# Initial loads and weight preparation as jobs of the static schedule

### Which function is being tuned?

```python
def fp4_quant_dequant(x):
    xb = x.reshape(shape[:-1] + (shape[-1] // 16, 16))
    scale = jnp.maximum(jnp.max(jnp.abs(xb), axis=-1, keepdims=True) / 6.0, 1e-12)
    xn = xb / scale
    return (_GRID[jnp.searchsorted(_MID, jnp.abs(xn))] * jnp.sign(xn) * scale).reshape(shape)

mod = (_silu(L0_c) @ L0_wmod).reshape(4, 6, 1, -1)
sa, ca, ga, sb, cb, gb = (mod[:, k] for k in range(6))
ga = (2 * (ga >= 0) - 1) * jnp.maximum(jnp.abs(ga), 0.25)        # gb alike
h = _layernorm(x) * (1 + ca) + sa
x = x + ga * attention0(h)          # q, k, v = h @ wq.T, ...; softmax over queries, triangular
h = _layernorm(x) * (1 + cb) + sb
x = x + gb * ffn(h)                 # fp4_linear with w_gate, w_up, w_down
# layer 2, modulated the same way: attention with 16 heads, then 16-head attention
# and 8 experts, 2 for each token
```

### What does the change do?

The prologue goes away as straight-line code. Its steps become jobs of a new lane: silu of c, the modulation matmuls in three pieces, the row arithmetic (done for four gates at once), the store, the fills, and the quantisation of each weight in three pieces with its turns. The loads stay ahead of the schedule, in a new order: x of batch 0, c and the modulation weights, then the rest. The first attention matmul waits for all weights, `round_a` of batch 0 for the quantisation in the order. The scheduler is given arrival times of the inputs. The temporaries of the quantisation move to another buffer, which the modulation rows use until they are stored. `WEIGHTS` and `TURN` get new values.

```diff
+def start_jobs():
+
+    jobs = [job("act", "cs", cost=0.3, kind="silu", after=[("wmod_in", 0)])]
+    for k in range(3):
+        jobs.append(job("pe", "modp", k, cost=4.0, after=[("cs",), ("wmod_in", k)], kind="f32", banks="pair"))
+        jobs.append(job("dve", "mod_out", k, cost=1.3, after=[("modp", k)], frees=("modp", k)))
+    jobs.append(job("dve", "mods", cost=7.0, after=[("mod_out", 2)]))
+    jobs.append(job("sp", "mod_store", cost=0.4, lag=2.2, after=[("mods",)]))
+    jobs.append(job("sp", "modc_in", 0, cost=0.4, lag=2.5, after=[("mod_store",), ("x_in", 0)]))
+    jobs.append(job("sp", "fills", cost=6.0, lag=14.0, after=[("modc_in", 0)]))
+    for m in range(3):
+        for k in range(3):
+            jobs.append(job("dve", "wquant", m, k, cost=(9.5, 4.9, 4.8)[k] * (1, 1, 0.72)[m],
+                            after=[("raw_in", m), ("mod_store",)]))
+        for c in range(2):
+            jobs.append(job("pe", "wturn", m, c, cost=1.3 if m < 2 else 1.6 - 0.8 * c, after=[("wquant", m, 2)], kind="f32", banks="pair"))
+            jobs.append(job("act", "wturn_out", m, c, cost=1.0 if m < 2 else 1.2 - 0.6 * c, after=[("wturn", m, c)], frees=("wturn", m, c)))
+    jobs.append(job("pe", "bturn", cost=0.2, after=[("weights_in",)], kind="f32", banks="side"))
+    jobs.append(job("dve", "bturn_out", cost=0.3, after=[("bturn",)], frees=("bturn",)))
+    return jobs
+
+
 def attention0_jobs(n):
...
-    jobs = [job("sp", "x_in", n, cost=0.8, lag=6.0, after=[("sums_out", n - 1, 3), ("alpha", n - 1, 3)] * (n > 0) + [("base_out", n - 3)] * (n > 2)
+    jobs = [job("sp", "x_in", n, cost=3.7, lag=3.0 if n else 2.2, after=[("mod_store",)] * (n == 0) + [("sums_out", n - 1, 3), ("alpha", n - 1, 3)] * (n > 0) + [("base_out", n - 3)] * (n > 2)
                 + [("values", 2 * GROUPS * (n - 2) + GROUPS - 1)] * (n > 1))]
...
-        jobs.append(job("dve", "stats1", n, half, cost=1.5 + 0.7 * half, after=[("x_in", n)]))
+        jobs.append(job("dve", "stats1", n, half, cost=1.5 + 0.7 * half, after=[("x_in", n) if n else ("x0_in",)]))
...
-            jobs.append(job("dve", "round_a", n, i // 2, cost=3.6, after=[("ln2", n, i)]))
+            jobs.append(job("dve", "round_a", n, i // 2, cost=3.6, after=[("ln2", n, i)] + [("wquant", 2, 2)] * (n == 0)))
...
-WEIGHTS = (0.8, 0.573, 1.261, 0.933, 1.25, 0.977, 0.586)
-TURN = {"pe": 13.0, "act": 3.0}
+WEIGHTS = (0.8, 0.602, 1.576, 0.933, 1.25, 0.858, 0.167, 0.664)
+TURN = {"pe": 10.0, "act": 10.0}
...
+INPUTS = {("x0_in",): 6.0, ("wmod_in", 0): 10.0, ("wmod_in", 1): 13.0, ("wmod_in", 2): 16.0, ("weights_in",): 34.0,
+          ("raw_in", 0): 22.0, ("raw_in", 1): 25.0, ("raw_in", 2): 28.0}
...
+    lanes.append(start_jobs())
...
+            sp.dma_start(x[0][:], A["x"][0].rearrange("(t p) d -> p t d", p=P)).then_inc(s_x, 16)
+            for L in range(2):
+                sp.dma_start(cT[:, L], A[f"cT{L}"].rearrange("(c p) b -> p c b", p=P)).then_inc(s_ct, 16)
+            for L in range(2):
+                for i in range(MP):
+                    sp.dma_start(wmod_piece(L * MP + i), A[f"wmod{L}"].rearrange("(c p) n -> p c n", p=P)[
+                        :, :, i * BANK:(i + 1) * BANK]).then_inc(s_wm[(L * MP + i) // 2], 16)
+            for i, name in enumerate(("alpha", "beta", "gamma")):
+                sp.dma_start(abg[:, i:i + 1], A[name].partition_broadcast(P)).then_inc(s_ct, 16)
+            for name, dst in (("wq", w0[:, 0]), ("wk", w0[:, 1]), ("wv", w0[:, 2])):
+                sp.dma_start(dst, A[name].rearrange("(c p) n -> p c n", p=P)).then_inc(s_w, 16)
...
-            for i, name in enumerate(("alpha", "beta", "gamma")):
-                sp.dma_start(abg[:, i:i + 1], A[name].partition_broadcast(P)).then_inc(s_w, 16)
-            for L in range(2):
-                sp.dma_start(cT[:, L], A[f"cT{L}"].rearrange("(c p) b -> p c b", p=P)).then_inc(s_w, 16)
-                for i in range(MP):
-                    sp.dma_start(wmod_piece(L * MP + i), A[f"wmod{L}"].rearrange("(c p) n -> p c n", p=P)[
-                        :, :, i * BANK:(i + 1) * BANK]).then_inc(s_w, 16)
             sp.dma_start(braw, A["b1"].rearrange("e (c p) -> (e c) p", p=P)).then_inc(s_braw, 16)
-            sp.wait_ge(s_modw, 1)
-            sp.dma_start(mod_d, mod_rows[0:B].rearrange("b m d -> b (m d)")).then_inc(s_mods, 16)
-            sp.wait_ge(s_mods, 16)
-            sp.wait_ge(s_wc, 3)
+            def mod_store():
+                sp.wait_ge(s_modw, 1)
+                sp.dma_start(mod_d, mod_rows[0:B].rearrange("b m d -> b (m d)")).then_inc(s_mods, 16)
...
+                else:
+                    sp.wait_ge(s_mods, 16)
+                    columns()
...
-            late_modulation(0)
-
-            sp_jobs = {"x_in": x_in, "modc_in": modc_in, "split_out": split_out, "base_out": base_out,
+            def fills():
+                sp.wait_ge(s_const, 1)
+                sp.wait_ge(s_marks, 1)
+                for e in range(NE):
+                    sp.dma_start(mt_d[e * REG:e * REG + B * T].rearrange("(p a) k -> p (a k)", p=P),
+                                 yT[:, 0:32 * MW]).then_inc(s_fill, 16)
+                sp.dma_start(mt_d[DUMMY:DUMMY + P], yT[:, 0:MW]).then_inc(s_fill, 16)
+                zeros = D // (HG * HD)
+                sp.dma_start(xs_d[DUMMY:DUMMY + P].rearrange("p (a d) -> p a d", d=HG * HD),
+                             zero[:].unsqueeze(1).broadcast_to([P, zeros, HG * HD])).then_inc(s_fill, 16)
+                sp.dma_start(acc_d[B * T:2 * B * T].rearrange("(p s) d -> p (s d)", p=P).rearrange("p (a d) -> p a d", d=HG * HD),
+                             zero[:].unsqueeze(1).broadcast_to([P, B * T // P * zeros, HG * HD])).then_inc(s_fill, 16)
+
+            sp_jobs = {"mod_store": mod_store, "fills": fills, "x_in": x_in, "modc_in": modc_in, "split_out": split_out, "base_out": base_out,
                        "stack": stack, "maxima": maxima, "w1_in": w1_in, "consts_in": consts_in,
                        "w2_in": w2_in, "x_get": x_get}
-            sp.wait_ge(s_const, 1)
-            sp.wait_ge(s_marks, 1)
-            for e in range(NE):
-                sp.dma_start(mt_d[e * REG:e * REG + B * T].rearrange("(p a) k -> p (a k)", p=P),
-                             yT[:, 0:32 * MW]).then_inc(s_fill, 16)
-            sp.dma_start(mt_d[DUMMY:DUMMY + P], yT[:, 0:MW]).then_inc(s_fill, 16)
-            zeros = D // (HG * HD)
-            sp.dma_start(xs_d[DUMMY:DUMMY + P].rearrange("p (a d) -> p a d", d=HG * HD),
-                         zero[:].unsqueeze(1).broadcast_to([P, zeros, HG * HD])).then_inc(s_fill, 16)
-            sp.dma_start(acc_d[B * T:2 * B * T].rearrange("(p s) d -> p (s d)", p=P).rearrange("p (a d) -> p a d", d=HG * HD),
-                         zero[:].unsqueeze(1).broadcast_to([P, B * T // P * zeros, HG * HD])).then_inc(s_fill, 16)
             run("sp", sp_jobs)
...
+            def wquant(m, k):
...
+                raw, tmp, c = blocks(raw_bufs[m]), blocks(quant_t), blocks(quant_c)
+                if k == 0:
+                    if m == 0:
+                        dve.wait_ge(s_mods, 16)
+                    dve.wait_ge(s_wld[m], 16)
+                    scales(raw, n, p)
+                    scaled(raw, tmp, n, p)
+                elif k == 1:
+                    rounded(tmp, c)
                     dve.drain()
+                else:
+                    dve.tensor_tensor(tmp, tmp, c, ALU.subtract)
                     dve.drain()
+                    dve.tensor_tensor(raw, tmp, spread(sc[0:p, 0:n], p, n), ALU.mult)
+                    dve.drain().then_inc(s_wq, 1)
+
+            def mod_out(k):
+                bank = filled(dve, "modp", k)
+                dve.tensor_copy(er_flat[0:B, 2 * k * BANK:2 * (k + 1) * BANK], bank2(bank)[0:B]).then_inc(s_read["dve"], 1)
+
+            def mods():
+                dve.drain()
+                halves = mod[0:B].rearrange("b l (s m) d -> b (l s) m d", m=MODS // 2)
+                one_plus, gates = halves[:, :, CA], halves[:, :, GA]
+                sign = ks[1][:].rearrange("p a g t -> p (a g t)").bitcast(F32)[0:B, 0:4 * D].rearrange("b (k d) -> b k d", d=D)
+                dve.tensor_scalar(one_plus, one_plus, 1.0, None, ALU.add)
+                dve.tensor_scalar(sign, gates, 0.0, 2.0, ALU.is_ge, ALU.mult)
+                dve.drain()
+                dve.scalar_tensor_tensor(out=gates, in0=sign, scalar=-1.0, in1=gates, op0=ALU.add, op1=ALU.mult)
+                dve.drain()
+                dve.tensor_scalar(gates, gates, 0.25, None, ALU.max)
+                dve.drain()
+                dve.scalar_tensor_tensor(out=gates, in0=sign, scalar=-1.0, in1=gates, op0=ALU.add, op1=ALU.mult)
+                dve.drain()
+                dve.wait_ge(s_ct, 16 * 5)
+                for i, k in enumerate((1, 0)):
+                    dve.tensor_scalar(mod_rows[0:B, 2 * MODS + i], mod[0:B, 1, GA], abg[0:B, k:k + 1], None, ALU.mult)
+                dve.wait_ge(s_const, 1)
```

(192 more changed lines are left out.)

7 lines of the change are left out of this document (removed).

### What does the profiler show before the change?

How to read it: one execution, slowest core, us unless ns; L and a number is a source line. 1 busy time by engine, 2 the same in 40 slices (tenths; PEclk the granted TensorE clock), 3 DMA queues, 4 the chain that set the end, 5 groups by cost and what they waited for, 6 DMA issues and landing times.

```text
span 3036.2 us, 47854 instructions
## 1 busy us (share of the span) xinstructions
PE 2540.8 (84%) x15323; PEld 1541.6 (51%) x15324; DVE 1749.0 (58%) x3374; ACT 1278.0 (42%) x2956; POOL 794.1 (26%) x906
## 2 busy tenths in 40 slices
PE   2465779988889998889999698998758997799997
PEld 1243544445444454544445354444333476799996
DVE  7015745677765568787655778678536543233332
ACT  0211144544455554336555344565434662233332
POOL 1102331124321023724011471222430026122221
PEclk9677989989899999899999799999878998899998
DMA  3400041101420110314110030331144344566665
GB/s 108 101 0 0 1 155 22 22 1 63 147 72 22 39 27 25 125 24 153 26 42 22 31 122 22 84 85 41 51 145 113 108 119 140 140 182 181 182 179 157
DMA packets 189692, 248.97 MB, mean 82 GB/s; under 512 B 51242, under 2 KB 149354, under 8 KB 189290
## 3 DMA queue, kind: packets, MB, share of 16 engines
q1 hardware_dynamic: 173758, 227.44, 25.3%
q0 software_dynamic: 15728, 18.92, 3.7%
HBM read 167.04 MB, written 82.67 MB: 82 GB/s over the span
## 4 chain that ended last, share of the span: by engine, by line
PE 53%; issue 17%; DVE 10%; POOLq 6%; POOL 4%; DMA 4%; ACT 3%; DVEq 2%; SPq 1%; ACTq 1%
PE ps L2309 8%; PE ps L2316 7%; PE ps L2287 7%; PE ps L2239 6%; PE ps L2269 6%; DVE mcol L1961 5%; PE ps L2139 4%; PE ps L2112 3%; PE ps L2155 2%; PE ps L2121 2%; PE ps L2165 2%; POOL xs_d L1281 2%; POOL mt_d L1282 2%; DMA ks<-parts_d 1%; PE ps L2183 1%
## 5 line engine op out<-in xcount | busy, mean ns | idle before, releaser
L1461 ACT ACTIVATE er<-ps 128x512 f32<-128x512 f32 (+3 forms) x1536 | 658.0, 494 | 586.6 <-PE ps L2273 299.6
L1961 DVE TENSOR_REDUCE mcol<-ps 128x1 f32<-128x768 f32 (+6 forms) x704 | 692.9, 1026 | 233.4 <-PE ps L2242 224.1
L2239 PE MATMUL ps<-ks,qs 96*128 96x512 bf16 (+3 forms) x1536 | 397.7, 342 | 77.5 <-DVE mcol L1961 53.8
L2269 PE MATMUL ps<-qs,ks 99*128 99x512 bf16 (+3 forms) x1536 | 429.4, 339 | 35.3 <-ACT er L1461 20.1
L2287 PE MATMUL ps<-er,vg 128*32 128x512 f32 (+3 forms) x3072 | 334.2, 513 | 17.4 <-POOLq L1226 14.0
L2309 PE MATMUL ps<-xgT,w1c 128*128 128x128 f32 x2272 | 272.1, 278 | 21.2 <-DVE yo L1930 17.5
L2309 PEld LDWEIGHTS ps<-xgT,w1c 128*128 128x128 f32 x2272 | 264.8, 195 | 23.0 <-issue 22.3
L2239 PEld LDWEIGHTS ps<-ks,qs 96*128 96x128 bf16 x1536 | 124.8, 100 | 288.2 <-DVE mcol L1961 174.9
L2316 PE MATMUL ps<-W2s,midT 128*128 x1136 | 260.9, 383 | 9.3 <-issue 3.8
L2269 PEld LDWEIGHTS ps<-qs,ks 99*128 99x128 bf16 x1536 | 146.5, 99 | 237.1 <-ACT er L1461 139.9
L2316 PEld LDWEIGHTS ps<-W2s,midT 128*128 128x128 f32 x1136 | 213.0, 192 | 38.3 <-issue 11.5
(11 more groups left out here) (308 smaller groups left out, 3614.4 us busy)
## 6 DMA issues: line engine op xcount, KB each, us to landing
w1c<-in_W SPq DMA_DIRECT2D x71, 1024.0 KB
parts_d<-split_p SPq DMA_DIRECT2D x64, 384.0 KB, 2.6
qs<-parts_d SPq DMA_DIRECT2D x64, 384.0 KB, 5.4
ks<-parts_d SPq DMA_DIRECT2D x64, 384.0 KB, 6.5
parts_d<-split_p SPq DMA_DIRECT2D x64, 256.0 KB, 2.8
xg<-xs_d SPq DMA_DIRECT2D x71, 128.0 KB
parts_d<-split_p SPq DMA_DIRECT2D x64, 128.0 KB, 2.8
W2s<-in_W SPq DMA_DIRECT2D x8, 1024.0 KB, 10.5
```

The lines of the kernel that those rows point to most:

```text
L1461: act.activation(er[:, piece % ER, off:], ps[:, bank, off:], ACT.Exp, scale=SCALE1).then_inc(s_read["act"], 1)
L1961: dve.reduce_max(units, part, AX.X, negate=True).then_inc(s_read["dve"], 1)
L2239: mm = pe.matmul(part, qs[slot][0:STACK, half, hh, qt % 4 * P:(qt % 4 + 1) * P], ks[slot][0:STACK, lo // BANK, hh, 0:n], start=True, stop= ...
L2269: mm = pe.matmul(ps[:, bank, off:], ks[slot][0:STACK + NPART, kt // 4, hh, kt % 4 * P:(kt % 4 + 1) * P], qs[slot][0:STACK + NPART, qc, hh, ...
```

### How long did it take before?

| | |
|---|---|
| time, median of 3 runs | 3041.08 us (3035.01 to 3043.44) |
| the profiled execution | 3037.94 us, span 3036.2 us |
| mean granted TensorE clock | 0.919 of full speed |
| busy share PE / DVE / ACT / POOL | 84% / 58% / 42% / 26% |
| chain that ended last | PE 53%, issue 17%, DVE 10% |
| TensorE busy in the first 125 us (25 us stretches) | 0.00, 6.10, 11.53, 2.45, 6.09 us |
| x of batch 0, from issue to landing | 24.6 us |
| constant fill of 4096 KB, from issue to landing | 21.4 us |

### What did the forecast say?

The prediction took the first 120 us to be bound by a serial prologue, not an engine. It summed 3041 - 70 (earlier start) + 8 (quantisation beside attention) = 2979 us, reordering counted as zero, range 2958 to 3002.

### What happened to the run time?

Change in run time: -1.5%.

| | median | ratio to before, 95% interval |
|---|---|---|
| before | 3039.86 us (3035.01 to 3043.44, 4 runs) | |
| after | 2992.55 us (2987.80 to 2996.26, 4 runs) | 0.9845 (0.9826 to 0.9863) |

The change takes 47 us off, 1.6%, and the interval is clear of no change. The profiled execution's span went from 3036.2 to 2985.7 us.

The account below looks back on a forecast made before the run.

Parts of the forecast that it names:

- A saving ahead of batch 0 shifts the whole program: Start to first attention matmuls of batch 0 (122.83 us): all later work needs that batch, so time saved ahead shifts nearly everything.
- The first attention matmul near 53 us, 70 us gained: Prologue: with quantisation, third weight's transposes and fills off the path, batch 0's attention matmuls start near 53 instead of 122.83 us.
- where 22 were estimated: Modulation in the prologue: first matmul to store, 25.2 us before, estimated at 22 with the fused row arithmetic.
- the loads were forecast for 20: Initial loads: x and modulation weights, about 4 MB at 200 GB/s, are in by about 20 us.
- the store was put at about 44 us: Store of the modulation rows: at about 44 us, where it was issued at 74.31 before.
- where 9 were estimated: Between modulation store and first attention matmuls: store, column loads and transposes take an estimated 9 us.
- The rounding costs 8 us beside the attention, because its pieces hold row maxima back: Batch 0 attention: of 44 us VectorE quantisation, some 30 fit before the first row maximum; pieces between maxima cost 8 us.
- 14 expected: Batch 0 attention: the remaining 14 us of quantisation fall between row maxima, which come every 9.6 us on the chain.
- The reordering of the later work is zero, give or take 12 us: Later stages: changed lane weights and table-switch prices reorder the whole rest, counted as zero, give or take 12 us.
- The way to slower that the prediction named: Later stages: new order feeds TensorE worse, costing more than the 62 us gained, ending near 3060 us; chance of slower 0.04.

### Why was the prediction right or wrong?

**The main cause** of the 47 us is the shorter start: with the initial loads reordered, the modulation computed first and the weights rounded beside the attention, the first attention matmul of batch 0 came at 50.61 us instead of 122.83. With this start alone, and every later job in the old order, the kernel took 2973.61 us, ratio 0.9791 to the kernel before (3036.85 us, timed beside it), against 0.9845 for the whole change; with the new order alone behind the old start it took 3055.64 us, ratio 1.0058. The start gains about 63 us and the new order gives some 16 to 19 back. The forecast of 2979 us had the start at 70 us less 8, close to the 63, and the order at nothing.

**A saving ahead of batch 0 shifts the whole program: right.** With the order of the later jobs unchanged, a lead of 62.0 us at the end of batch 0's attention was 65.4 us at the last scatter, 2800 us later. The Trainium skill (Perfetto Trace Analysis, Optimization Strategies) advises, when the matmul engine waits for others, to work on those that block the critical path; the traces agree: TensorE was busy for 26 of the first 125 us before, and 72 of them (7.72, 7.12, 24.39, 14.88 and 17.61 us in the five stretches of 25 us) after.

**The first attention matmul near 53 us, 70 us gained: right, 50.61 and 72.2, in part by luck.** Its terms were off in opposite directions. The modulation from first matmul to store took 19.7 us where 22 were estimated, and began at 17.28 us, when the loads were forecast for 20; the store was put at about 44 us, 2 more than these two add up to, and was issued at 37.00. From the store's issue to the first attention matmul it took 13.6 us where 9 were estimated: the store 3.4 us until it was seen, seven issues and loads up to 49.0 us, then the transposed rows. Both parts of the change count: with the rounding and the transposes put back ahead of the attention, and the rest of the change kept, that matmul came at 87.36 us and the kernel took 3016.51 us, ratio 0.9938.

**The rounding costs 8 us beside the attention, because its pieces hold row maxima back: the mechanism wrong, and the size too small.** The attention of batch 0 lost 11.9 us of the lead: 2.7 in its first 32 matmuls, which took 16.82 us instead of 14.11 at a granted clock of 0.83 instead of 0.98, and 9.2 after the first row maximum, 9.0 of them up to the fourth. About as much rounding fell there as forecast (15.3 us of VectorE work, 14 expected), but no row maximum waited for it: the first four began within 0.05 us of the end of their scores. With the rounding arithmetic left out, the stretch from the first to the fourth row maximum was only 1.6 us shorter (38.29 instead of 39.92 us, 30.92 before), and that is one GpSimd multiplication on the chain, which took 2.20 us beside a rounding instruction of VectorE and 0.46 without it. More was lost by what comes with the rounding on other engines: transposes behind the scores on TensorE and their copies on ScalarE put the exponentials off by 4.1 us in all, and by 4.0 with the rounding arithmetic left out. With rounding, transposes and copies all put ahead of the attention, that delay was gone and the stretch took 33.59 us; the 2.7 us above the 30.92 are matmuls that ran at a mean granted clock of 0.75 instead of 0.83. That 8 came as near to 11.9 as it did is luck.

**The reordering of the later work is zero, give or take 12 us: this is the step that failed.** It cost 16 us with the new start (2973.61 against 2989.8, which is 0.9845 of the same 3036.85 us) and 19 us with the old one, more than the margin, and it kept the time 13.6 us above the 2979 predicted. The way to slower that the prediction named, a new order that feeds TensorE worse, is thus there, but at a quarter to a third of what the start gains. With the new lane weights and switch prices 2369 of the 3352 job places on TensorE hold another job. TensorE's idle time for row maxima in the second layer was 64 us with the new order and 54 with the old one, at the same start, and for the GpSimd half of the rounding of activations 69 and 51 us; with the old start it was 67 and 54, and 69 and 51. That these waits are where the loss arises is read from the traces and was not tested: together they grew by 28 us, all idle time of TensorE by 11.7. By the scheduler's own cost estimates both orders end within half a microsecond of each other behind the new start (2525.9 and 2525.4), so a choice between them by those estimates says nothing of the 16 us on the chip.

Not separated: which of the changed numbers (a lane's weight or the price of a switch) makes the order worse, and how the gain of the start that is there without rounding beside the attention (36 us by the ratios) divides among the order of loads, the early modulation and the fills. Neither was run.

### What carries over to other kernels?

Look first for time in which the busiest engine stands idle: here a hand-written prologue in front of a scheduled program was a serial chain, with TensorE busy for 26 of the first 125 us, and moving its loads and interleaving its work was worth 63 us, carried to the end. When a change also re-tunes a scheduler, test the two apart by replaying the old order, for two orders that the scheduler's estimates put 0.5 us apart were 16 us apart on the chip. And work that "fits into idle time" of one engine brings its successors along: price the transposes and copies on the engines of the chain, not only the arithmetic.

### What was not expected of the hardware?

A small load issued behind large ones took long to land: the 512 bytes of gamma were issued at 7.10 us, behind x and the modulation weights (4 MB issued from 0.79 us on), and landed 9.89 us later, where they took 2.8 us in the kernel before, issued at 22.03 us. Silu of c waits for all the small loads together and so began at 17.02 us, though c itself had been issued at 1.31 us and gamma is not needed before the store. What a silu that waits for c alone would give was not run.

The same 32 first attention matmuls took 16.82, 15.35, 14.01 and 14.11 us in four kernels (the change, the one without rounding, the one with the rounding ahead, and the kernel before), at a mean granted clock, while they ran, of 0.83, 0.91, 1.00 and 0.98 of 2.4 GHz. Time multiplied by clock gives 13.8 to 14.0 us in all four, so the 2.8 us between them go with the clock. In the first two kernels TensorE had stood idle for some 17 us right up to them and the clock was at 1.2 GHz (0.50) for their first 5.7 and 2.7 us; in the other two, transposes of a few us came right before them and the clock was at 2.4 GHz almost from their start.

The GpSimd multiplication of 128x128 values took 2.20 us while VectorE ran a TENSOR_TENSOR of 88x2048 values that had begun 0.4 us earlier, and it ended 0.3 us after that instruction; in the kernels in which VectorE did no rounding there it took 0.46 us.
